# A four-layer graph network on one core: constants on two queues, own rows and index additions one step earlier

**Trace summary.** How to read it: one execution, slowest core, us unless ns; L and a number is a source line. 1 busy time by engine, 2 the same in 40 slices (tenths; PEclk the granted TensorE clock), 3 DMA queues, 4 the chain that set the end, 5 groups by cost and what they waited for, 6 DMA issues and landing times. The chain is left out here.

```text
span 2650.0 us, 46205 instructions
## 1 busy us (share of the span) xinstructions
PE 2218.0 (84%) x12335; PEld 1587.7 (60%) x12335; DVE 2179.7 (82%) x8097; ACT 1765.9 (67%) x3624; POOL 1974.6 (75%) x1561
## 2 busy tenths in 40 slices
PE   3999999999999999999933465656999999587774
PEld 2777777777777777777722454533667776244442
DVE  4888888888888888888835798867999999488886
ACT  2888888888888887555512577744899998433331
POOL 5888888878888887477761777768868873477775
PEclk9999999999999999999965788878999999788786
DMA  3444433322222221233339666636566664111110
GB/s 74 101 114 122 113 104 89 96 61 67 71 63 69 71 63 43 39 45 43 47 58 290 185 186 201 173 84 170 166 202 224 223 215 167 49 29 36 36 37 23
DMA packets 289687, 281.61 MB, mean 106 GB/s; under 512 B 52606, under 2 KB 201454, under 8 KB 289449
## 3 DMA queue, kind: packets, MB, share of 16 engines
q1 hardware_dynamic: 246249, 234.17, 28.3%
q0 software_dynamic: 43200, 44.70, 9.6%
HBM read 137.89 MB, written 142.34 MB: 106 GB/s over the span
## 5 line engine op out<-in xcount | busy, mean ns | idle before, releaser
L623 POOL TENSOR_TENSOR rn<-chv,mhalf 128x4 f32<-128x4 f32 (+2 forms) x368 | 735.0, 2005 | 270.4 <-DVE chv L1395 99.8
L848 PEld LDWEIGHTS pm<-Wf,gT 128*128 128x128 f32 x3936 | 468.3, 192 | 57.9 <-issue 57.9
L848 PE MATMUL pm<-Wf,gT 128*128 128x128 f32 x3936 | 479.2, 275 | 0.0
L842 PE MATMUL pm3a<-w_n,Wf 128*128 128x512 f32 x492 | 260.5, 611 | 3.2 <-ACT w_n L1089 2.8
L842 PE MATMUL pm3b<-w_n,Wf 128*128 128x512 f32 x492 | 251.7, 593 | 0.0
L1053 ACT ACTIVATE gT<-pm3a,bf1c 128x512 f32<-128x512 f32 x246 | 167.4, 680 | 90.1 <-PE pm3a L842 90.1
L807 PE MATMUL pT<-ident,w_xh 128*128 128x128 f32 x1032 | 161.1, 280 | 46.3 <-ACT w_h L1220 18.9
L807 PEld LDWEIGHTS pT<-ident,w_xh 128*128 128x128 f32 x1032 | 124.2, 144 | 109.4 <-issue 65.4
L1053 ACT ACTIVATE gT<-pm3b,bf1c 128x512 f32<-128x512 f32 x246 | 168.1, 683 | 13.4 <-PE pm3b L842 5.2
L1057 ACT ACTIVATE oB<-ub,ynm 128x128 f32<-128x128 f32 x392 | 170.6, 486 | 0.0
L842 PEld LDWEIGHTS pm3b<-w_n,Wf 128*128 128x128 f32 x492 | 93.0, 190 | 119.0 <-issue 85.9
(11 more groups left out here) (340 smaller groups left out, 6179.6 us busy)
## 6 DMA issues: line engine op xcount, KB each, us to landing
table_y<-oB SPq DMA_DIRECT2D x97, 256.0 KB
xin<-in_x_dram SPq DMA_DIRECT2D x66, 256.0 KB
table_c<-oA SPq DMA_DIRECT2D x65, 256.0 KB
out_dram<-s2b SPq DMA_DIRECT2D x65, 256.0 KB
table_y<-X SPq DMA_DIRECT2D x51, 256.0 KB, 3.8
gT<-table_y SPq DMA_DIRECT2D x38, 256.0 KB, 4.4
xin<-table_b SPq DMA_DIRECT2D x34, 256.0 KB, 3.0
table_b<-s2b SPq DMA_DIRECT2D x33, 256.0 KB
```

What stands on the lines that cost most here:

```text
L623: return POOL.tensor_tensor(out, in_, mhalf[:, 0:in_.shape[-1]], ALU.pow)
L842: pe.matmul(pm3[c % 2][:], Wf1[:, c * P:(c + 1) * P], f(w["n2"][:]), start=True, stop=True).then_inc(mm3_done, 1)
L848: mm = pe.matmul(pm4[:, r * D:(r + 1) * D], gT[:, c, r * P:(r + 1) * P], Wf2[:, c, :], start=(c == 0 and r == 0), stop=(c == 3), skip_grou ...
```

**Old kernel.**

| | us |
|---|---|
| time, median of 3 runs | 2652.23 (2650.64 to 2658.2) |
| profiled execution, its own time | 2652.35 |
| its span | 2650.0 |
| TensorE busy in the span | 2218.0 (84%) |
| GpSimd busy, 30 to 60 us | 26.52 of 30 |
| TensorE busy, 60 to 200 us | 139.94 of 140 |
| TensorE busy, 1200 to 1300 us (edge steps) | 98.28 of 100 |
| TensorE busy, 1345 to 1392 us | 8.37 of 47 |
| the 20 matmuls of one `add` | 1272.07 to 1274.35 |
| first loads of stage two issued | 1384.25 |

**Task.**

```python
x = layernorm(x + L0(x))   # xn = LN(x); msg = relu(xn[src] + edge_attr); aggr = segment_sum(msg, dst)
                           # h = relu(((1+eps)*xn + aggr) @ Wg1 + bg1) @ Wg2 + bg2; x1 = x + h
                           # x1 + gelu(LN(x1) @ Wf1 + bf1) @ Wf2 + bf2
x = layernorm(x + L1(x))   # (1+eps)*X + segment_sum(X[col], row)
x = layernorm(x + L2(x))   # agg, W1, batch norm, relu, W2, relu
x = layernorm(x + L3(x))   # attention over the edges of a destination
```

**Modification.** Three things are done. ScalarE's queue issues the first 24 constants; SyncE's issues the first two groups of node rows, six constants, the tables, and then the last two constants; ScalarE runs one small activation before it waits. In step 0 GpSimd does the powers ahead of its gathers. And `add`, `put` and the load of their keys take place one step earlier, with three buffers for the sums and their indices instead of two; to allow this, ScalarE writes the own rows before the four GELUs of the step and not after them.

```diff
-        self.add = s - 6 - NG if 0 <= s - 6 - NG < EG else None
-        self.put = s - 7 - NG if 0 <= s - 7 - NG < EG else None
+        self.add = s - 5 - NG if 0 <= s - 5 - NG < EG else None
+        self.put = s - 6 - NG if 0 <= s - 6 - NG < EG else None
...
-        sums2 = [w["h"][:], w["xh1"][:]]
+        sums3 = [w["h"][:], w["xh1"][:], w["xhs"][:]]
...
@@ block.sync @@
-            for dst, src in const_dmas():
-                sp.dma_start(dst, src).then_inc(const_loaded, 16)
+            def constants(first, end):
+                for dst, src in list(const_dmas())[first:end]:
+                    sp.dma_start(dst, src).then_inc(const_loaded, 16)
+            load(0)
+            load(1)
+            constants(BY_ACT, BY_ACT + 6)
             sp.wait_ge(pool_const, POOL_CONST)
...
             sp.dma_start(newest.rearrange("(p r) o -> p (r o)", p=MAP_P), own_row).then_inc(tables_written, 16)
-            load(0)
-            load(1)
+            constants(BY_ACT + 6, None)
             sp.wait_ge(tables_written, 16 * 8)
...
-                k = q.s - 5 - NG
+                k = q.s - 4 - NG
@@ block.gpsimd, step @@
+                if s > 0:
+                    unit_gathers(s)
                 if s < BATCHES:
...
                     inverse_root(rn[:, s % 2, 0, 0:q.width], vv[:, 0:q.width]).then_inc(powc, 1)
+                if s == 0:
+                    unit_gathers(s)
@@ block.scalar @@
+            for dst, src in list(const_dmas())[0:BY_ACT]:
+                act.dma_start(dst, src).then_inc(const_loaded, 16)
+            act.wait_ge(pool_const, POOL_CONST)
+            A.activation(h_sums[:, 0, 0:1], fresh[:], ACT.Identity)
             act.wait_ge(const_loaded, CONST)
             act.wait_ge(setup_dve, SETUP_DVE)
-            act.wait_ge(pool_const, POOL_CONST)
...
+                        act.wait_ge(te_done, UNITS)
-                    ge(act, l1_added[k % 2], 16 * R * (k // 2))
-                    A.copy(f(sums2[k % 2]), pT1[:]).then_inc(l1["rows"], 1)
+                    ge(act, l1_added[(k + 1) % 2], 16 * R * ((k - 1) // 2))
+                    A.copy(f(sums3[k % 3]), pT1[:]).then_inc(l1["rows"], 1)
...
+                if ou is not None and ou >= NG:
+                    act.wait_ge(nm_made, s)
...
+                    last.then_inc(xA_made, 1)
                 gelu(0)
                 gelu(1)
...
                 gelu(2)
                 gelu(3)
-                if ou is not None and ou >= NG:
-                    act.wait_ge(nm_made, s)
...
-                    last.then_inc(xA_made, 1)
```

More of the change, by code:

```diff
@@ L240, in build @@
         put_at = sb("put_at", [P, 2, R], I32)
-        sums_at = sb("sums_at", [P, 2, R], I32)
+        sums_at = sb("sums_at", [P, 3, R], I32)
         spare_i = sb("spare_i", [P, R], I32)
@@ L329, in build @@
         CONST = 16 * len(list(const_dmas()))
+        BY_ACT = 24
         POOL_CONST, ROWS_READY, SETUP_DVE, TABLES = 13, 14, 22, 16 * 11
@@ L448, in _, with load @@
         def _(sp):
-            for dst, src in const_dmas():
-                sp.dma_start(dst, src).then_inc(const_loaded, 16)
+            def load(m):
+                ge(sp, xh1_made, m - 2)
+                ge(sp, xb_made, m - 2)
+                ge(sp, xc_made, m - 2)
+                row = LAST if m == NG - 1 else m * G
+                sp.dma_start(xin3[m % 3], rows4(a["x"][row:row + G, :])).then_inc(x_loaded[m % 3], 16)
+            def constants(first, end):
[4 more added lines that the diff above has]
+            constants(BY_ACT, BY_ACT + 6)
             sp.wait_ge(pool_const, POOL_CONST)
@@ L652, in map_scatter, with unit_gathers @@
                                         oob_is_err=False).then_inc(map_put, 16)
[L654 to L660, removed]
+            def unit_gathers(s):
                 for ahead in (3, 2):
@@ L671, in step @@
                             dst_gather(t)
+            def step(q):
+                s = q.s
+                if 0 <= s - 1 < NG:
+                    m = s - 1
+                    pool.wait_ge(x_loaded[m % 3], 16 * (m // 3 + 1))
+                    ge(pool, x1_made, m - 1)
+                    POOL.tensor_tensor(xb_ring[m % 2], xin3[m % 3], bcast(bg2r), ALU.add).then_inc(xb_made, 1)
+                if s > 0:
+                    unit_gathers(s)
                 if s < BATCHES:
@@ L710, in step @@
                     for r in range(R):
-                        POOL.indirect_dma_start(Y, bass.IndirectOffsetOnAxis(ap=sums_at[:, k % 2, r:r + 1], axis=0),
-                                                sums2[k % 2][:, r, :], None, bounds_check=SPARE + G - 1,
+                        POOL.indirect_dma_start(Y, bass.IndirectOffsetOnAxis(ap=sums_at[:, k % 3, r:r + 1], axis=0),
+                                                sums3[k % 3][:, r, :], None, bounds_check=SPARE + G - 1,
                                                 compute_op=ALU.add).then_inc(l1_added[k % 2], 16)
@@ L1108, in step @@
                     y_rows([0, 1])
+                if ou is not None and ou >= NG:
+                    act.wait_ge(nm_made, s)
+                    b = (s - 1) % 2
+                    for r in range(R):
+                        last = A.activation(X[:, R * edge_of(ou) + r, :], ub[:, ou % 2, r, :], ACT.Identity,
+                                            scale=rn[:, b, 0, r:r + 1], bias=rn[:, b, 1, r:r + 1])
+                    last.then_inc(xA_made, 1)
                 gelu(0)
@@ L1468, in step @@
                     dve.wait_ge(l1["mul"], l1.at("mul", k + 1))
-                    ge(dve, l1_added[k % 2], 16 * R * (k // 2))
-                    V.tensor_tensor(sums_at[:, k % 2, 0:R], sm[:, 4, :], own, ALU.add).then_inc(l1["idx"], 1)
+                    ge(dve, l1_added[(k + 1) % 2], 16 * R * ((k - 1) // 2))
+                    V.tensor_tensor(sums_at[:, k % 3, 0:R], sm[:, 4, :], own, ALU.add).then_inc(l1["idx"], 1)
             for s in range(STEPS + 1):
```

**Predicted.** It took constants to bind the start, TensorE (98% busy) the edge steps, and a serial chain of additions the end of stage one. Gains 7.5 + 8.3 + 1 = 16.8 us, less 1, gave 2636.4 us, range 2629 to 2645.

**Effect.** About level: a run takes 0.46% less time than it did.

| | before | after |
|---|---|---|
| time, median of 5 runs each, us | 2652.23 (2650.64 to 2658.2) | 2640.62 (2639.37 to 2644.67) |
| ratio after to before | | 0.9954, 95% interval 0.9939 to 0.9969 |
| span of the profiled execution, us | 2650.0 | 2637.9 |

The changed kernel is 11.6 us faster by the medians, 12.2 us (0.46%) by the ratio. I forecast 2636.4 us, within 2629 to 2645: the time lies in the range, and about three quarters of the forecast gain came.

What follows compares the result with a forecast made beforehand.

Steps and rivals of the forecast that it cites:

- TensorE sets the edge steps: Edge steps at the end of stage one: TensorE is 98% busy, so matmuls added to a step lengthen it.
- the constants would bind the start: Start: 24 constants on ScalarE's queue, 0.47 us apiece, issued by about 12 us, landed by about 16; src_i 8 us earlier.
- the forecast 13.5 us: Start: the tables, issued after eight transfers instead of 32, should land near 13.5 us.
- the 1 us taken off for slower issue: Start: 1 us subtracted from the 16.8 us gain for slower issue on ScalarE's queue.
- putting the first power ahead of the gathers gains little: Step 0 on GpSimd: 5.1 us of gathers moved behind, same work, 88% busy; it first idles 0.6 us for the variance.
- The 7.5 us of the start: Start: gain counted from src_i coming 8 us earlier and the new order of power and gathers.
- moving a sum (2.4 us of matmuls) up one step makes the first such step 2.4 us longer: First edge step with a moved sum: 2.4 us longer, as TensorE is 98% busy.
- The chain of additions: End of stage one: group 20 begins at about 1327.5 instead of 1335.8 us, pace kept behind it; 8.3 us gained.
- The 1 us for the third buffer: Edge steps: the third buffer removes small stalls of ScalarE's copy, 1 us gained.
- The rival, own rows that hold up the GELUs: Edge steps: 25 steps grow by 1.64 us each, 41 us against 17 gained, 2676 us; slower 0.03.

**Why the prediction was right, and where its sizes were off.**

Main cause. The kernel became 11.6 us faster (2652.23 to 2640.62 us) by two gains that sum up at the end of its first stage, where the last addition into the table was issued 11.4 us earlier (1369.60 against 1381.04). About half comes from the start, where index tables and constants no longer queue behind each other; the other half from a serial chain of additions that begins one step earlier. With the new start alone the kernel took 0.9973 of the time before (7.2 us less, interval 4.2 to 9.8), with the later part alone (sums, additions and own rows one step earlier, three buffers, the old start) 0.9971 (7.7 us less, 4.8 to 10.4). Both gains are those that were forecast; that TensorE sets the edge steps was wrong (point 4). The forecast gain of 15.8 us was 4.2 us too large by the medians, and the time lies in the range because the range held such an error.

1. That the constants would bind the start, on ScalarE's queue, and that the table conversion on VectorE would come 8 us earlier, was right: it moved from 24.91 to 16.82 us, 8.1 earlier. It was close, as the tables were not there by the forecast 13.5 us. SyncE's queue issued their last load at 13.75 us, and with the 2.22 us that this took to be seen before (issued at 22.69, conversion at 24.91) it landed at about 16.0, an estimate, against 16.17 for the last constant. ScalarE's queue issued its 24 transfers between 0.80 and 13.74 us, 0.54 us each on average against the 0.47 assumed (four of one vector took 3.29 us where SyncE's queue had needed 1.93). The last constant still landed at 16.17 us for the 16 forecast, so the 1 us taken off for slower issue was not needed. The Trainium skill, DMA: Bandwidth & Descriptors, section Rules for kernel authors, says that spreading transfers over issuing engines only saves the time of issue. The trace agrees: before, the 32 constants held one queue from 0.80 to 15.98 us, and what was gained is the time that the tables stood behind them.

2. That putting the first power ahead of the gathers gains little was right in direction: GpSimd's work sets the first steps, its order does not. The first power's result came 12.4 us earlier and the next step's only 7.15. With the gathers put back in front, from its first work to step 1's offsets GpSimd needed 17.63 us against 17.77, and it began 0.8 us sooner after the indices. From the indices to step 1's offsets it took 18.8 us in the three kernels that gather first and 19.8 in the five that do not. The new order so costs 0.9 us, where the prediction had 0.6, and the 8.1 us of point 1 less this are the 7.15 that arrived.

3. The 7.5 us of the start were right for steps 1 to 3 (7.1 us of lead in the profiled execution) and not for what follows. In step 4 the lead fell to 5.66 us. The prediction had no term for this: the first steps in which TensorE has a full load meet it at half its later rate. A pair of 128x512 matmuls took 2.07 us up to about 57 us and 1.02 us after, the two levels of 1.2 and 2.4 GHz. In eight executions of eight kernels step 4 was between 9.60 and 12.56 us long, and the shorter the earlier the rate had risen ahead of it; with the new start alone it rose at 50.5 us, step 4 took 9.60 us and the lead grew to 9.0. VectorE's wait for TensorE in that step (2.81 us, before 1.34, with the new start alone none) is the whole difference: without it the step is 9.6 us long in all eight. The five kernels with the new start and the new order had leads of 5.7 to 9.0 us after step 4, so that 7.5 lies among them is luck of the execution as much as of the sum. An attempt to force the early rise by extra matmuls was undone by 6.6 us of idle time, so that the early rise shortens the step stands by the order of the eight, not by an intervention.

4. The step that was mis-sized is "moving a sum (2.4 us of matmuls) up one step makes the first such step 2.4 us longer". It cost 4.5 us. The prediction read TensorE's 98% busy time as the limit of the edge steps. With 1.33 us of matmuls taken from each of them their length stayed at 12.10 us, the first moved sum still cost 4.56 us, and TensorE's wait for VectorE in each step grew from 0.19 to 1.53 us. With 0.84 us taken from VectorE the length fell to 11.68, TensorE never idled, and VectorE waited up to 0.43 us a step for it. VectorE sets them. Its busy time in the 12.08 us is 10.57 us, but it also waits twice in each step for something that it cannot overlap, 0.30 us for its own statistics and 0.93 us for GpSimd's power; the other 0.28 us are gaps of 0.04 us or less. And the moved work is more on VectorE than on TensorE: comparing the keys and counting duplicates is about 3.7 us a group. The two waits, in VectorE's timeline of one edge step of the changed kernel:

```profile
1309.56 0.19 DVE L1398 TENSOR_TENSOR chd<-st 128x16 f32<-128x16 f32 x1 [0.30 <-DVE st L1321]
...
1311.71 0.16 DVE L1423 SCALAR_TENSOR_TENSOR rn<-chs,rn 128x4 f32<-128x4 f32 x1 [0.93 <-POOL rn L627]
```

The stretch from step 102's offsets to step 106's holds these comparisons for two groups before and for three after. Its busy times, before and then after, with the numbers of instructions (TensorE, its weight loads, VectorE, ScalarE, GpSimd; then the granted clock, DMA share and GB/s):

```profile
1065.61:1108.43 42.82, 42.58 (x259) 31.42 (x258) 36.98 (x140) 24.61 (x43) 16.08 (x13) 1.00 0.15 29
```

```profile
1059.92:1107.28 47.36, 46.65 (x292) 35.11 (x290) 40.63 (x157) 25.34 (x44) 22.58 (x17) 1.00 0.22 35
```

The stretch grew by 4.54 us: 3.65 of VectorE's work and 0.9 of its idle time. GpSimd, which has four more transfers in it, is not what held VectorE: the wait for its power stayed at 0.90 to 0.93 us. Nor are the own rows, which moved in the same steps: ScalarE's first GELU waits 0.39 us for TensorE there as in the later steps. No run moved the own rows alone.

5. The chain of additions behaved as read: each group begins after the last has landed, 9.6 to 10.9 us apart, and all of it moved. It did not quite keep its pace: from group 20 to group 24 it took 39.72 us before and 40.32 after, and what takes the 0.6 us is not shown. With the later part alone group 20 began 6.25 us earlier, which is the 10.70 us between groups 19 and 20 less the 4.45 by which that kernel ran late by then, and group 24 5.61 us earlier. The prediction had 10.7 less 2.4, 8.3 us.

6. The 1 us for the third buffer did not come. ScalarE's copies no longer wait for additions (before: `w_h` 1.85 us of idle time ahead of the copy at 1276.35 us; after: 1.54 us, ended by TensorE's sums), but ScalarE idles anyway. Over all edge steps the lead grew by 0.2 us (1.13 at step 105, 1.32 at step 126), and this is not the buffer's doing as far as the traces show: two steps of 12.32 and 12.42 us before took 12.09 after, but what had lengthened them was 0.27 and 0.35 us of idle time on VectorE ahead of reading its own results, no wait for a copy.

7. The rival, own rows that hold up the GELUs, did not happen: 1.64 us went into 1.93 us of idle time and left 0.39.

In sum, by the traces of the two profiled executions: 7.15 - 1.49 up to step 4, - 4.53 up to step 105, + 0.19 in the further edge steps, + 10.12 in the chain of additions, 11.44 us in all. The prediction had 7.5 for the start, 8.3 for the earlier additions and 1 for the third buffer, less 1 for slower issue: 15.8. Against the traces the start was 1.8 us too large, the additions 2.7 and the buffer 0.8, less the 1 us that was taken off.

**What to carry to other kernels.**

An engine that is busy 98% of a stretch need not set its length: one that is busy 87% and has two short waits in each turn, for results of its own pipeline or of another engine's, can be the limit. Busy time alone does not rank them: here VectorE's busy time and its two waits sum to 11.80 us a step, and TensorE's busy time to 11.90. What told them apart is who waits for whom: TensorE's one idle time in a step, of 0.19 us, was ended by VectorE, and VectorE never waited for TensorE. Look for this before a piece of work is priced, and price the piece on every engine that it uses, not on the one where it looks large.

When a serial tail is started one step earlier, the gain is the length of the step less the whole of what the step now carries in addition. And a start that is brought forward meets TensorE's rise to its full rate, which here came at another moment in each execution; look at the first loaded step of more than one execution.

**What the runs showed of the hardware.**

The rise of TensorE's rate at the start did not come at a fixed time. In four kernels with one and the same start it came at 50.5, 53.8, 54.7 and 57.4 us, and the lead at step 4 was 9.0, 7.5, 6.6 and 5.7 us. In the kernel with extra matmuls it came first ahead of 31 us, and after 6.63 us without a matmul TensorE was back at half the rate (four transposes in 1.11 us at 40.59 us, 0.60 at the full rate). The Trainium skill, TensorE: Matmul & The Clock Gate, section Part 1: The HAM clock gate, says that the throttled state is the default and that activity releases it, and calls the transition variable from run to run. The timelines agree in both: the first pair of 128x512 matmuls of the changed kernel, at 28.20 us, took 2.08 us, and the rises lie up to 7 us apart.

The column of the granted clock did not show this. Over the half-rate stretch of the changed kernel it reads 1.00, while a half-rate stretch of the kernel with extra matmuls, whose granted clock had risen and fallen before, reads 0.50 (busy time by stretch, the changed kernel first):

```profile
48.00:57.00 9.00, 7.30 (x20) 4.25 (x20) 7.46 (x29) 6.42 (x10) 8.04 (x8) 1.00 0.51 62
```

```profile
36.00:54.00 18.00, 10.51 (x27) 5.89 (x28) 13.70 (x48) 9.49 (x18) 16.05 (x14) 0.50 0.35 70
```

Ahead of the first change of rate in a trace the durations of the matmuls are to be read, not the column.

The later stages, which the change does not touch, differ by up to 3 us between executions: with the start alone the last addition came 9.3 us earlier than before but the span was only 6.4 us shorter (2643.6 against 2650.0), with the mean clock at 0.910 against 0.915. Effects of this size are seen in a trace up to a named point, and only in the mean of many runs in the time.
